# Layer normalisation in quarters of four tiles, under the cross attentions and under the expert gather

## What was changed

The normalisation is split in four quarters of four tiles, each with three steps: statistics (VectorE), power (GpSimd), scaling (VectorE). In the two cross attentions a quarter is one group of queries: its statistics follow the output of the group's last tile, its scaling stands at chunk 16 of the next pass, and its transposes and copies to `core.xT` become two more side uses (`x_chan`) at chunks 18 and 19, with the copy on VectorE. The order of `y_chan` and `out` is changed so that the transpose of the next tile comes before the projection of this one. In the expert layer the statistics, powers and scalings stand inside the loops of the gather, and the stores of the output in the same block. `layer_norm` remains a block only after the other three sublayers, and works in quarters there too.

```diff
+def quarter_statistics(core, dve, nth, g):
...
+    for t in range(g * QUARTER, (g + 1) * QUARTER):
+        last = nc.vector.bn_aggr(core.mean_var[:, t, :], core.stats[:, t, :])
+    last.then_inc(s_dve, 1)
+    dve.wait_ge(s_dve, QUARTERS * nth + g + 1)
+    nc.vector.tensor_scalar(core.var_eps[:, mine], core.mean_var[:, mine, 1], EPS, None, ALU.add).then_inc(var_ready, 1)
+def quarter_power(core, pool, nth, g):
...
+    pool.wait_ge(var_ready, QUARTERS * nth + g + 1)
+    nc.gpsimd.tensor_tensor(core.rstd[:, mine], core.var_eps[:, mine], core.minus_half[:, mine], ALU.pow).then_inc(rstd_ready, 1)
+def quarter_scaled(core, dve, nth, g):
...
+    dve.wait_ge(rstd_ready, QUARTERS * nth + g + 1)
+    for t in range(g * QUARTER, (g + 1) * QUARTER):
+        nc.vector.tensor_scalar(core.x[:, t, :], core.x[:, t, :], core.mean_var[:, t, 0:1],
+                                core.rstd[:, t:t + 1], ALU.subtract, ALU.mult).then_inc(x_ready, 1)
...
-            for t in range(TILES):
-                last = nc.vector.bn_aggr(core.mean_var[:, t, :], core.stats[:, t, :])
...
+            for g in range(QUARTERS):
+                quarter_statistics(core, dve, nth, g)
+            for g in range(QUARTERS):
+                quarter_scaled(core, dve, nth, g)
...
+            for g in range(QUARTERS):
+                quarter_power(core, pool, nth, g)
...
-        if g > 0 and s in (3, 6, 9, 12):
-            out.append(("y_chan", g - 1, (3, 6, 9, 12).index(s)))
-        if g > 0 and s in (5, 8, 11, 14):
-            out.append(("out", g - 1, (5, 8, 11, 14).index(s)))
+        if g > 0 and s in (3, 5, 8, 11):
+            out.append(("y_chan", g - 1, (3, 5, 8, 11).index(s)))
+        if g > 0 and s in (6, 9, 12, 14):
+            out.append(("out", g - 1, (6, 9, 12, 14).index(s)))
+        if g > 0 and s in (18, 19):
+            out.append(("x_chan", g - 1, s - 18))
...
+                if g > 0:
+                    quarter_power(core, pool, core.nth, g - 1)
+            quarter_power(core, pool, core.nth, GROUPS - 1)
...
+                elif what == "x_chan":
+                    for t in range(QT):
+                        pe.wait_ge(core.ln_sems[3], TILES * core.nth + g * QT + t + 1)
+                        done = nc.tensor.transpose(bank[:, t * P:(t + 1) * P], core.x[:, g * QT + t, a * P:(a + 1) * P], core.ident[:, :])
...
+                elif what == "x_chan":
+                    dve.wait_ge(n_done, n + 1)
+                    done = nc.vector.tensor_copy(core.xT[:, a, columns(g)], bank)
...
-                    nc.vector.bn_stats(core.stats[:, t, :], core.x[:, t, :])
+                    step.after(nc.vector.bn_stats(core.stats[:, t, :], core.x[:, t, :]))
+                    if a == QT - 1:
+                        quarter_statistics(core, dve, core.nth, g)
...
+                    if g > 0 and s == 16:
+                        quarter_scaled(core, dve, core.nth, g - 1)
...
+            o = core.out.rearrange("b (t p) c -> p (b t) c", p=P)
+            for g in range(QUARTERS):
+                sp.wait_ge(core.ln_sems[3], TILES * core.nth + QUARTER * (g + 1))
+                sp.dma_start(o[:, QUARTER * g:QUARTER * (g + 1), :],
+                             core.x[:, QUARTER * g:QUARTER * (g + 1), :]).then_inc(core.ln_sems[6], 16)
...
+                if t % QUARTER == QUARTER - 1 and t > QUARTER:
+                    quarter_power(core, pool, core.nth, t // QUARTER - 1)
+            quarter_power(core, pool, core.nth, QUARTERS - 1)
...
+                if t % QUARTER == QUARTER - 1:
+                    dve.wait_ge(summed, t + 1)
+                    quarter_statistics(core, dve, core.nth, t // QUARTER)
+                if t % QUARTER == 0 and t >= 2 * QUARTER:
+                    quarter_scaled(core, dve, core.nth, t // QUARTER - 2)
+            for g in range(QUARTERS - 2, QUARTERS):
+                quarter_scaled(core, dve, core.nth, g)
...
+NORMALISING = (1, 4, 5)
...
-            layer_norm(core, nth, out if n == layers[-1] else None)
+            if n not in NORMALISING:
+                layer_norm(core, nth)
```

More of the change, by code:

```diff
@@ L96, in __init__ @@
         self.x_loaded = self.sem("x_and_context_loaded")
+        self.nth, self.copied_before = 0, 0
         self.w_down = sb("mla_w_down", [P, KT, P])
@@ L152, in load_tokens, with layer_norm @@
                  d["ctx_chan"].rearrange("(k p) n -> p k n", p=P)).then_inc(core.x_loaded, 16)
-def layer_norm(core, nth, out=None):
+QUARTERS = 4
+QUARTER = TILES // QUARTERS
+def quarter_statistics(core, dve, nth, g):
+    nc = core.nc
+    s_dve, var_ready = core.ln_sems[0], core.ln_sems[1]
+    mine = slice(g * QUARTER, (g + 1) * QUARTER)
+    for t in range(g * QUARTER, (g + 1) * QUARTER):
[4 more added lines that the diff above has]
+def quarter_power(core, pool, nth, g):
+    nc = core.nc
+    var_ready, rstd_ready = core.ln_sems[1], core.ln_sems[2]
+    mine = slice(g * QUARTER, (g + 1) * QUARTER)
+    pool.wait_ge(var_ready, QUARTERS * nth + g + 1)
+    nc.gpsimd.tensor_tensor(core.rstd[:, mine], core.var_eps[:, mine], core.minus_half[:, mine], ALU.pow).then_inc(rstd_ready, 1)
+def quarter_scaled(core, dve, nth, g):
+    nc = core.nc
+    rstd_ready, x_ready = core.ln_sems[2], core.ln_sems[3]
+    dve.wait_ge(rstd_ready, QUARTERS * nth + g + 1)
+    for t in range(g * QUARTER, (g + 1) * QUARTER):
+        nc.vector.tensor_scalar(core.x[:, t, :], core.x[:, t, :], core.mean_var[:, t, 0:1],
+                                core.rstd[:, t:t + 1], ALU.subtract, ALU.mult).then_inc(x_ready, 1)
+def layer_norm(core, nth):
     nc = core.nc
     RING = 4
-    GROUP = 4
-    COPIES = TILES // GROUP * KT
-    s_dve, var_ready, rstd_ready, x_ready, xT_in_psum, xT_copied, stored = core.ln_sems
+    COPIES = QUARTERS * KT
+    x_ready, xT_in_psum, xT_copied = core.ln_sems[3:6]
     with ExitStack() as st:
@@ L169, in _ @@
         def _(dve):
-            step = Links(dve, s_dve, nth)
-            for t in range(TILES):
-                last = nc.vector.bn_aggr(core.mean_var[:, t, :], core.stats[:, t, :])
[L173 to L178, removed]
+            for g in range(QUARTERS):
+                quarter_statistics(core, dve, nth, g)
+            for g in range(QUARTERS):
+                quarter_scaled(core, dve, nth, g)
         @block.gpsimd
         def _(pool):
[L182 to L194, removed]
+            for g in range(QUARTERS):
+                quarter_power(core, pool, nth, g)
         @block.sync
@@ L201, in _ @@
         def _(pe):
-            for g in range(TILES // GROUP):
+            for g in range(QUARTERS):
                 for k in range(KT):
@@ L205, in _ @@
                     if n >= RING:
-                        pe.wait_ge(xT_copied, COPIES * nth + n - RING + 1)
-                    for i in range(GROUP):
-                        pe.wait_ge(x_ready, TILES * nth + GROUP * g + i + 1)
+                        pe.wait_ge(xT_copied, COPIES * core.copied_before + n - RING + 1)
+                    for i in range(QUARTER):
+                        pe.wait_ge(x_ready, TILES * nth + QUARTER * g + i + 1)
                         last = nc.tensor.transpose(ring[:, n % RING, i * P:(i + 1) * P],
-                                                   core.x[:, GROUP * g + i, k * P:(k + 1) * P], core.ident[:, :])
+                                                   core.x[:, QUARTER * g + i, k * P:(k + 1) * P], core.ident[:, :])
                     last.then_inc(xT_in_psum, 1)
@@ L214, in _ @@
         def _(act):
-            for g in range(TILES // GROUP):
+            for g in range(QUARTERS):
                 for k in range(KT):
                     n = g * KT + k
-                    act.wait_ge(xT_in_psum, COPIES * nth + n + 1)
+                    act.wait_ge(xT_in_psum, COPIES * core.copied_before + n + 1)
                     nc.scalar.activation(core.xT[:, k, g * BANK:(g + 1) * BANK], ring[:, n % RING, :],
                                          ACT.Copy).then_inc(xT_copied, 1)
+    core.copied_before += 1
 def latent_attention(core, d):
@@ L2014, in _ @@
             rounds(sp, E // PER, one_round)
+            o = core.out.rearrange("b (t p) c -> p (b t) c", p=P)
+            for g in range(QUARTERS):
+                sp.wait_ge(core.ln_sems[3], TILES * core.nth + QUARTER * (g + 1))
+                sp.dma_start(o[:, QUARTER * g:QUARTER * (g + 1), :],
+                             core.x[:, QUARTER * g:QUARTER * (g + 1), :]).then_inc(core.ln_sems[6], 16)
+            sp.wait_ge(core.ln_sems[6], 16 * QUARTERS)
         @block.tensor
@@ L2224, in build @@
         constants_and_loads(core, d)
+        core.out = out
         held = {}
@@ L2248, in build @@
                 make_weights()
+            core.nth = nth
             LAYERS[n](core, d)
```

## What the kernel has to compute

```python
def _layernorm(x, axis=-1, eps=1e-05):
    m = jnp.mean(x, axis=axis, keepdims=True)
    v = jnp.var(x, axis=axis, keepdims=True)
    return (x - m) / jnp.sqrt(v + eps)
...
    x = _layernorm(x + _L0_attn_ref(x, ...))      # latent attention, 16 heads of 64, causal in windows
    x = _layernorm(x + _L0_xattn_ref(x, ctx_1024, ...))  # cross attention, 16 heads of 16
    x = _layernorm(x + _L0_ffn_ref(x, ...))       # feed-forward with matrices made from 16 tokens
    x = _layernorm(x + _L1_attn_ref(x, ...))      # gated linear attention
    x = _layernorm(x + _L1_xattn_ref(ctx_1024, ctx_1024, x, ...))  # cross attention
    x = _layernorm(x + _L1_ffn_ref(x, ...))       # 8 experts, the best 2 of each token, capacity 640
    return x
```

## Where the time went without the edit

| | |
|---|---|
| time, median of 3 runs (lowest to highest) | 1763.82 us (1761.41 to 1766.51) |
| the profiled execution: time, span of its trace | 1764.63 us, 1762.6 us |
| busy share of the span: TensorE, its weight loads | 83%, 50% |
| VectorE, ScalarE, GpSimd | 52%, 31%, 39% |
| granted clock of TensorE, mean | 0.915 |
| x scaled (VectorE, 128x256, 96 times) | 400 / 408 / 420 ns least / median / most |
| power (GpSimd, 128x16, 6 times) | 2899 / 2920 / 2938 ns |

### Its profile

How to read it: one execution, slowest core, us unless ns; L and a number is a source line. 1 busy time by engine, 2 the same in 40 slices (tenths; PEclk the granted TensorE clock), 3 DMA queues, 4 the chain that set the end, 5 groups by cost and what they waited for, 6 DMA issues and landing times. The chain is left out here.

```text
span 1762.6 us, 21228 instructions
## 1 busy us (share of the span) xinstructions
PE 1455.1 (83%) x6565; PEld 872.9 (50%) x6565; DVE 911.2 (52%) x1756; ACT 543.7 (31%) x1011; POOL 679.5 (39%) x961
## 2 busy tenths in 40 slices
PE   7999999999999788999699886668589973199950
PEld 4565556555555674454466532224345433077740
DVE  4665566556655457554440379982665533011125
ACT  3444544454444323334322230004314331022100
POOL 3777777877788414000200114552400002500024
PEclk9999999999999889999799888779899995599985
DMA  3331222122213318420000000000433102333323
GB/s 88 80 88 40 54 53 50 42 49 54 53 38 87 106 50 139 96 38 2 1 0 0 1 1 0 1 0 1 112 46 48 20 1 72 122 104 124 98 63 110
DMA packets 73605, 93.82 MB, mean 53 GB/s; under 512 B 15025, under 2 KB 50882, under 8 KB 73154
## 3 DMA queue, kind: packets, MB, share of 16 engines
q1 hardware_dynamic: 70034, 84.30, 19.5%
q0 software_dynamic: 3072, 8.39, 1.5%
q10 hardware_dynamic: 432, 0.26, 0.0%
HBM read 46.00 MB, written 16.91 MB: 36 GB/s over the span
## 5 line engine op out<-in xcount | busy, mean ns | idle before, releaser
L710 ACT ACTIVATE x_tok<-mla_banks 128x512 f32<-128x512 f32 (+3 forms) x384 | 168.7, 489 | 296.7 <-PE mla_banks L603 287.3
L485 POOL TENSOR_TENSOR mla_sums_by_key<-mla_sums_by_key,x_tok 128x512 f32<-128x512 f32 (+3 forms) x256 | 225.4, 902 | 25.3 <-POOL x_tok L462 11.8
L619 PE MATMUL mla_banks<-x_tok,mla_v_tok 128*64 128x512 f32 (+3 forms) x768 | 145.7, 500 | 22.8 <-POOL x_tok L462 22.4
L783 DVE TENSOR_REDUCE mla_part_max<-mla_banks 128x1 f32<-128x512 f32 (+3 forms) x256 | 132.6, 579 | 59.8 <-PE mla_banks L545 33.9
L602 PE MATMUL mla_banks<-mla_q_split,mla_k_high 128*128 128x512 f32 (+3 forms) x384 | 147.6, 392 | 0.5 <-DMA mla_q_and_shift<-mla_shift_rows 0.2
L1298 ACT ACTIVATE x_scratch<-x_banks 128x512 f32<-128x512 f32 x160 | 90.7, 599 | 136.2 <-PE x_banks L1224 102.2
L603 PE MATMUL mla_banks<-mla_q_and_shift,mla_k_low_and_one 128*128 128x512 f32 (+3 forms) x384 | 130.4, 348 | 0.0
L1359 DVE TENSOR_REDUCE x_neg_max<-x_banks 128x2 f32<-128x308 f32 x256 | 105.9, 471 | 36.7 <-PE x_banks L1191 36.6
L1693 PE MATMUL gla_acc<-gla_q_state,gla_collect 128*128 128x512 f32 x128 | 84.9, 798 | 47.2 <-POOL gla_q_state L1769 47.0
L1769 POOL TENSOR_TENSOR gla_q_state<-gla_state,gla_q_chan 128x1024 f32<-128x1024 f32 x32 | 77.1, 2410 | 112.3 <-DVE gla_state L1890 112.3
L1148 POOL TENSOR_TENSOR x_tok<-x_tok,x_bias_out 128x1024 f32<-128x1024 f32 x8 | 19.0, 2375 | 258.9 <-PE x_banks L1232 258.9
(11 more groups left out here) (264 smaller groups left out, 2991.9 us busy)
## 6 DMA issues: line engine op xcount, KB each, us to landing
mla_k_high<-mla_k_high SPq DMA_DIRECT2D x64, 128.0 KB, 2.3
mla_q_and_shift<-mla_q_split SPq DMA_DIRECT2D x64, 128.0 KB, 2.3
mla_inv_sum<-mla_inverse_sums SPq DMA_DIRECT2D x32, 256.0 KB, 3.9
x_q_stack<-x_chan_high SPq DMA_DIRECT2D x64, 128.0 KB
moe_w<-in_moe_w SPq DMA_DIRECT2D x16, 512.0 KB, 6.3
rows_by_expert<-zeros SPq DMA_DIRECT2D x10, 512.0 KB, 4.1
moe_x_expert<-rows_by_expert SPq DMA_DIRECT2D x8, 640.0 KB, 4.9
results_by_expert<-moe_y_expert SPq DMA_DIRECT2D x8, 640.0 KB, 4.2
```

What stands on the lines that cost most here:

```text
L485: nc.gpsimd.tensor_tensor(so_far, before, pT[:, slot + h, 0:n], ALU.add).then_inc(add_done, 1)
L619: done = nc.tensor.matmul(outp[HEAD[h], BANK - n:], v[:, half * SEQ_TILES + j, h, :], pT[:, slot + h, 0:n], start=(j == 0), stop=(j == QT ...
L710: nc.scalar.activation(pT[:, c % PR, 0:n], ring_t[:, c % TR, 0:n], ACT.Exp).then_inc(exp_done, 1)
L783: nc.vector.tensor_reduce(dst, side_bank(at)[:, 0:size], AX, ALU.max, negate=True).then_inc(n_free, 1)
```

## Measured

Change in run time: -1.6%.

The changed kernel takes 1736.95 us (median of 4 runs, 1736.35 to 1737.35) against 1764.87 us before (4 runs, 1761.41 to 1766.51): a ratio of 0.9844, 95% interval 0.9827 to 0.9861, 27.9 us less. The profiled execution took 1736.89 us, the span of its trace is 1735.1 us and the mean granted clock 0.923.

What follows compares the result with a forecast made beforehand. Outside the matmul streams, short serial chains were taken to bound the kernel. Net 11 us from the attentions, 6.5 from the end and 6 from the plain normalisations made 23.5 us, so 1740 us, 8 in 10 between 1729 and 1752.

Steps and rivals of the forecast that it cites:

- the two endings: Ends of both cross attentions, output steps then normalisation: each gains some 10.5 us, before 5 us given back inside each attention.
- A step falls to its TensorE work: Output steps ending each cross attention: 3.5 us a tile falls to about 2.4 with two tiles in flight, four taking 4 less.
- One quarter of the normalisation instead of the whole: Behind the last statistics of each cross attention: one quarter remains, about 6 us instead of 12.4.
- Five microseconds given back inside each attention: Three earlier quarters cost TensorE 1.3 us of transposes each; statistics delay the shift rows' copy 0.5 us twice: 5 us back.
- The end, 6.5 us: Kernel's end: two powers delay gathers 2 us, then one quarter remains, about 3.5 us instead of 12: 6.5 us gained.
- The three plain normalisations: The three remaining normalisations outside the cross attentions and the end: scaling starts 2 us earlier each, 6 us.
- The strongest way to a loss: GpSimd's power costs nearly 2.9 us at any width, so the kernel takes about 1768 us; slower had chance 0.03.

## Looking back

### Why the prediction came near, and where it missed

The forecast was 1740 us (1729 to 1752), faster; 1736.95 us was measured. The main cause was named: the two cross attentions ended in a serial chain of output steps and a whole normalisation, and that chain is now shorter. From the last transpose of the head results to the next stage the first takes 14.17 us instead of 28.67 and the second 14.16 instead of 27.02, 27.4 us in sum. Half of that is the order of the output steps: with the old order put back alone, the two stretches of steps grow by 13.0 us and the kernel takes 1751.5 us. The other half is the normalisation, where only a quarter is left behind the last tile. The changed attentions alone, without the other two parts of the change, bring the kernel from 1762.95 to 1751.33 us. But the sum came near partly by luck, because misses cancelled: the two endings brought 27.4 us where 21 were foreseen and the attentions gave back 7.2 us instead of 10, while the end of the kernel brought 4.7 us instead of 6.5 and the stages behind the attentions lost 5.1 us that the sum did not have.

- "A step falls to its TensorE work, about 2.4 us, 4 us less an ending": too small. From the last transpose of the head results to the last statistics the kernel takes 7.2 and 6.0 us less. The projection whose row the forecast went by took 2.04 us, and that was one at the granted clock of 0.50; with the two short transposes of its step it makes about 2.4 us. With two tiles in flight TensorE waits less, the clock stays at 1.00, the projection takes 1.03 to 1.10 us and a step 1.2 to 1.5 us. The step that failed is to have taken a duration at the halved clock as the engine's work. The 3.5 us a tile of the old order were also those of the halved clock: in the second attention the first two steps took 2.9 and 2.6 us, at 1.00 and 0.90. With the old order put back alone, a step at the clock of 1.00 takes 2.70 us, so most of the gain is the wait for VectorE's copy and the rest the clock. The Trainium skill, in "TensorE: Matmul & The Clock Gate", section "What's actually happening", has the half clock as the default state that activity releases. The traces agree for these steps, with 0.50 among the old ones of the first attention, which wait long, and 1.00 among the new ones, which hardly do. The router's matmuls go the other way: before the change the clock fell from 1.00 to 0.50 in the middle of them, with TensorE busy in 9.84 of 9.90 us.
- One quarter of the normalisation instead of the whole, 6 us instead of 12.4: right. From the end of the last statistics to the next stage the kernel takes 5.5 us in both attentions instead of 12.8 and 12.4.
- Five microseconds given back inside each attention: near. The three earlier quarters of the normalisation stand between the shift rows of the third group (negated maxima of the scores, which TensorE transposes and VectorE copies between two groups) and the last transpose of the head results. That part of the first attention takes 71.5 us instead of 67.3: 1.38 us more where one quarter stands and 2.85 us more where two do, so 1.4 us a quarter for transposes and copies. The second attention takes the same 4.2 us more. The shift rows are copied only 0.2 us later, not 0.5. Over the whole attentions the traces show 5.2 and 2.0 us, and the rest is in their first parts, where no quarter stands yet.
- Not foreseen: the next stages start cold, 5.35 us in all. The router's 64 matmuls take 13.79 us instead of 9.85 and the feed-forward's first 32 take 8.55 instead of 7.14, where the 32 transposes of the old normalisation no longer run ahead of them. The granted clock is 0.50 when they start, and 1.00 before the change. With further matmuls keeping TensorE busy to the end of each attention they start at 1.00 and take 9.47 and 7.14 us, and the kernel 1732.0 us.
- The end, 6.5 us (8.5 us behind the last gather, less 2 us of delay): too large. From the first gather to the end the kernel takes 54.44 us instead of 59.12, 4.7 us less; with the old end put back alone, 59.39. Behind the start of the last sum 9.2 us remain instead of 17.5, so 8.3 us are gained, nearly the 8.5 foreseen. The gathers' issues take 2.4 us longer for the two powers among them, near the 2 us foreseen. What failed is the term put at nothing: the last sum starts 3.07 us after the end of the last gather's issue instead of 1.89, because its rows land later. The trace shows a store of a finished quarter in flight then, issued at 1720.16 us, and the two gathers issued behind it land 4.4 and 4.0 us after their start. The longest landing is 4.3 or 4.4 us in all five traces with these early stores and 3.1 to 3.3 us in the three without them. The powers and scalings among the gathers come and go with the stores, so that the store slows the gather is likely, but was not tried by itself. The Trainium skill, in "DMA: Bandwidth & Descriptors", section "Queues, rings and completion order", has each DMA engine take turns between its queues packet by packet. The longest landing of a gather, 4.4 us instead of 3.1, fits that.
- The three plain normalisations, 2 us earlier each: 3.24, 1.41 and 2.95 us, 7.6 instead of 6 in sum. With these three alone put back whole, their stretches grow by 7.1 us.
- The strongest way to a loss, a power that costs 2.9 us at any width, didn't come: four columns take 1.04 us.

The landing times of the gathers (from the start of the issue), in the changed kernel and in the one before:

```profile
DMA to landing us min/median/max: 2.7/2.8/4.4
```

```profile
DMA to landing us min/median/max: 2.7/2.7/3.1
```

### What to carry to other kernels

A short serial chain at a stage's end cost twice here: once in TensorE's waiting (2.70 us a step instead of about 1.3 at the full clock), and once in the clock that fell meanwhile (a projection of 2.04 us instead of 1.10). So the work of a step on TensorE is to be priced at the clock that it will have, and the granted clock of the window read beside the duration. Taking work off the end of a stage can leave the next stage cold; here 18 matmuls that nothing reads, placed in the pauses of each ending, won back 4.9 us. Splitting one wide instruction into quarters pays at the end of a chain when its cost follows its width: here the power took 2.92 us whole and 1.04 us a quarter, and a single row at the smaller width, read beforehand, would have told so.

### What was not expected of the hardware

A power on GpSimd takes 2920 ns for 128x16 and 1044 ns for 128x4: an estimate from these two widths is about 156 ns a column ((2920 - 1044) / 12) and some 420 ns besides. Before the change, the router's matmuls of eight columns fell from a granted clock of 1.00 to 0.50 although TensorE was busy all through the 9.85 us (2.78 of 2.80, 3.00 of 3.00, 4.06 of 4.10 us); after it, they started at 0.50 and stayed there for their whole 13.79 us, busy all the time too. And 14 matmuls that held the clock at 1.00 over the pause in each ending were worth little alone, 1734.77 us against 1736.95: behind them came eight transposes and a rest of 1.2 us, and the feed-forward's first 4.2 us ran at 0.59. With four more matmuls in that rest they ran at 1.00, and the kernel took 1732.02 us.
